# Attention's second product: native fp32 matmuls in place of three fp32r products

## The edit

Values and transposed probabilities are copied out of PSUM by ScalarE as plain fp32, where they were rounded to fp32r before. The low parts are no longer made. `attend` does one native fp32 matmul where it did three fp32r ones. What waited for the low parts now waits for ScalarE's copies.

```diff
-        v_hi = sb("v_hi", [P, NT, D], fp32r)
-        v_lo = sb("v_lo", [P, NT, D], fp32r)
+        v = sb("v", [P, NT, D])
...
-        pt_hi = [sb(f"pt_hi{g}", [P, sum(i + 1 for i in q), P], fp32r) for g, q in enumerate(GROUPS)]
-        pt_lo = [sb(f"pt_lo{g}", [P, sum(i + 1 for i in q), P], fp32r) for g, q in enumerate(GROUPS)]
+        pt = [sb(f"pt{g}", [P, sum(i + 1 for i in q), P]) for g, q in enumerate(GROUPS)]
...
-                act.activation(pt_hi[g][:, :, :], C[g % 2][:, 0:n * P].rearrange("p (n q) -> p n q", q=P),
-                               ACT.Copy).then_inc(pt_hi_a, 1)
+                act.activation(pt[g][:, :, :], C[g % 2][:, 0:n * P].rearrange("p (n q) -> p n q", q=P),
+                               ACT.Copy).then_inc(pt_a, 1)
...
-                act.activation(v_hi[:, HALF * h:HALF * (h + 1), :], A[h][:, :].rearrange("p (i d) -> p i d", d=D),
-                               ACT.Copy).then_inc(v_hi_a, 1)
+                act.activation(v[:, HALF * h:HALF * (h + 1), :], A[h][:, :].rearrange("p (i d) -> p i d", d=D),
+                               ACT.Copy).then_inc(v_a, 1)
...
                 if n == 0 and b > 0:
-                    pe.wait_ge(v_lo_d, 2 * (b - 1) + k + 1)
+                    pe.wait_ge(v_a, 2 * (b - 1) + k + 1)
...
                     if b == B - 2:
-                        pe.wait_ge(v_lo_d, 2 * B)
+                        pe.wait_ge(v_a, 2 * B)
...
             def attend(b, h):
-                pe.wait_ge(pt_lo_d, NG * b + 2 + h)
-                pe.wait_ge(v_lo_d, 2 * b + 1 + h)
+                pe.wait_ge(pt_a, NG * b + 2 + h)
+                pe.wait_ge(v_a, 2 * b + 1 + h)
                 for n in range(HALF):
                     i = HALF * h + n
                     g = pt_slot(i, 0)[0]
-                    mm = three(C[1 - h][:, n * D:(n + 1) * D],
-                               [lambda j, w=w: w[g][:, pt_slot(i, j)[1], :] for w in (pt_hi, pt_lo)],
-                               [lambda j, w=w: w[:, j, :] for w in (v_hi, v_lo)], range(i + 1))
+                    for j in range(i + 1):
+                        mm = pe.matmul(C[1 - h][:, n * D:(n + 1) * D], pt[g][:, pt_slot(i, j)[1], :], v[:, j, :],
+                                       start=(j == 0), stop=(j == i))
                 mm.then_inc(pv_pe, 1)
...
-            def low_v(b, h):
-                dve.wait_ge(v_hi_a, 2 * b + h + 1)
-                q = slice(HALF * h, HALF * (h + 1))
-                dve.tensor_tensor(v_lo[:, q, :], A[h][:, :].rearrange("p (i d) -> p i d", d=D), f(v_hi[:, q, :]),
-                                  ALU.subtract).then_inc(v_lo_d, 1)
...
-            def low_pt(b, g):
-                n = pt_hi[g].shape[1]
-                dve.wait_ge(pt_hi_a, NG * b + g + 1)
-                dve.tensor_tensor(pt_lo[g][:, :, :], C[g % 2][:, 0:n * P].rearrange("p (n q) -> p n q", q=P),
-                                  f(pt_hi[g][:, :, :]), ALU.subtract).then_inc(pt_lo_d, 1)
...
                 if live(i - 1):
                     row_max(i - 1, 2)
-                    low_v(i - 1, 0)
-                    low_v(i - 1, 1)
                     row_max(i - 1, 3)
-                    low_pt(i - 1, 0)
```

More of the change, by code:

```diff
@@ L165, in adaln_layer @@
         t_pe, t_hi_a, t_lo_d = sem("t_pe"), sem("t_hi_a"), sem("t_lo_d")
-        v_pe, v_hi_a, v_lo_d = sem("v_pe"), sem("v_hi_a"), sem("v_lo_d")
+        v_pe, v_a = sem("v_pe"), sem("v_a")
         sc_pe, max_d, exp_a = sem("sc_pe"), sem("max_d"), sem("exp_a")
-        pt_pe, pt_hi_a, pt_lo_d = sem("pt_pe"), sem("pt_hi_a"), sem("pt_lo_d")
+        pt_pe, pt_a = sem("pt_pe"), sem("pt_a")
         rden_d, pv_pe, y_d, x2_p = sem("rden_d"), sem("pv_pe"), sem("y_d"), sem("x2_p")
@@ L436, in exps, with copy_pt @@
                                accum_out=den[:, i:i + 1]).then_inc(exp_a, 1)
-            def round_pt(b, g):
-                n = pt_hi[g].shape[1]
+            def copy_pt(b, g):
+                n = pt[g].shape[1]
                 act.wait_ge(pt_pe, NG * b + g + 1)
@@ L450, in round_t, with copy_v @@
                 act.activation(t_hi[:, m, :], A[m][:, :], ACT.Copy).then_inc(t_hi_a, 1)
-            def round_v(b, h):
+            def copy_v(b, h):
                 act.wait_ge(v_pe, 2 * b + h + 1)
@@ L482, in step @@
                 if live(i - 1):
-                    round_v(i - 1, 0)
+                    copy_v(i - 1, 0)
                     exps(i - 1, 0)
                     exps(i - 1, 1)
-                    round_v(i - 1, 1)
+                    copy_v(i - 1, 1)
                     exps(i - 1, 2)
-                    round_pt(i - 1, 0)
-                    round_pt(i - 1, 1)
+                    copy_pt(i - 1, 0)
+                    copy_pt(i - 1, 1)
                     exps(i - 1, 3)
@@ L499, in step @@
                 if live(i - 1):
-                    round_pt(i - 1, 2)
+                    copy_pt(i - 1, 2)
                 if live(i - 2):
@@ L539, in _ @@
             relus(B - 3, 6)
-            round_v(B - 1, 0)
+            copy_v(B - 1, 0)
             exps(B - 1, 1)
             exps(B - 1, 2)
-            round_v(B - 1, 1)
-            round_pt(B - 1, 0)
+            copy_v(B - 1, 1)
+            copy_pt(B - 1, 0)
             exps(B - 1, 3)
-            round_pt(B - 1, 1)
+            copy_pt(B - 1, 1)
             relus(B - 3, 7)
@@ L549, in _ @@
             modulate(1, B - 2, 1)
-            round_pt(B - 1, 2)
+            copy_pt(B - 1, 2)
             for j in range(0, 7):
@@ L679, in transpose_p @@
                 else:
-                    pe.wait_ge(pt_lo_d, NG * b + 1)
+                    pe.wait_ge(pt_a, NG * b + 1)
                 for i in GROUPS[g]:
@@ L1014, in step @@
                     row_max(i - 1, 2)
-                    low_v(i - 1, 0)
-                    low_v(i - 1, 1)
                     row_max(i - 1, 3)
-                    low_pt(i - 1, 0)
                 if i == 1:
                     mod_columns(2, 1)
-                if live(i - 1):
-                    low_pt(i - 1, 1)
                 if live(i - 3):
@@ L1032, in step @@
                     recip(i - 1)
-                    low_pt(i - 1, 2)
                 if live(i + 1) and i > 0:
@@ L1110, in _ @@
             row_max(B - 1, 2)
-            low_v(B - 1, 0)
-            low_v(B - 1, 1)
             row_max(B - 1, 3)
-            low_pt(B - 1, 0)
             for j in range(5, 7):
                 accumulate(B - 3, j)
-            low_pt(B - 1, 1)
             accumulate(B - 3, 7)
@@ L1120, in _ @@
             weigh(B - 1, 0)
-            low_pt(B - 1, 2)
             end_aggregate(0)
```

## The program it belongs to

```python
h = _layernorm(x, axis=-1) * (1 + ca) + sa
q = h @ WQ
k = h @ WK
v = h @ WV
scores = jnp.einsum('bsd,btd->bst', q, k) / sqrt(256)
scores = jnp.where(causal, scores, -inf)
attention = softmax(scores)
x = x + ga * jnp.einsum('bst,btd->bsd', attention, v)    # the product that is changed
h = _layernorm(x, axis=-1) * (1 + cb) + sb
s = h @ Win + bin_                                       # (tokens, 64)
g = einsum('btmh,mh->btm', relu(s[..., None] * W1 + b1), W2) + b2
x = x + gb * (g @ Wout + bout)
```

## Baseline

| | before |
|---|---|
| median of 3 runs | 215.64 us (213.98 to 215.97) |
| profiled execution: its own time, its span | 215.16 us, 213.2 us |
| mean granted TensorE clock | 0.976 |
| TensorE matmul busy | 189.3 us (89%), 1190 instructions |
| TensorE weight load busy | 161.9 us (76%), 1190 instructions |
| VectorE busy | 168.4 us (79%), 398 instructions |
| ScalarE busy | 129.6 us (61%), 252 instructions |
| GpSimd busy | 112.4 us (53%), 141 instructions |

### Its profile

The page is one execution under the profiler, slowest core; times in us unless marked ns, Lnnn a source line. Parts: engine busy times, 40 slices in busy tenths (PEclk is TensorE's granted clock), DMA queues, the critical chain, the costliest instruction groups (busy, mean ns, idle before and its releaser), DMA issues. The chain is left out here.

```text
span 213.2 us, 3685 instructions
## 1 busy us (share of the span) xinstructions
PE 189.3 (89%) x1190; PEld 161.9 (76%) x1190; DVE 168.4 (79%) x398; ACT 129.6 (61%) x252; POOL 112.4 (53%) x141
## 2 busy tenths in 40 slices
PE   5599999999799999999999999999999997973724
PEld 4598898897689778976997699769977995742513
DVE  1323736988679998999899989998997798677983
ACT  2025249216777769575957595859485848687900
POOL 2502721386277829473937393739374234579830
PEclk9999999999999999999999999999999999998785
DMA  6951018005430001400200020002001100000222
GB/s 210 375 145 63 0 49 350 5 6 164 136 98 2 0 3 63 135 0 3 75 23 5 2 86 12 0 3 95 3 5 46 37 18 2 0 0 0 98 98 100
DMA packets 11638, 13.41 MB, mean 63 GB/s; under 512 B 1850, under 2 KB 10970, under 8 KB 11490
## 3 DMA queue, kind: packets, MB, share of 16 engines
q1 hardware_dynamic: 11044, 11.60, 16.1%
q10 hardware_dynamic: 576, 1.59, 2.0%
HBM read 8.96 MB, written 4.23 MB: 62 GB/s over the span
## 5 line engine op out<-in xcount | busy, mean ns | idle before, releaser
L921 DVE SCALAR_TENSOR_TENSOR acc<-relu,w2c,acc 128x512 f32<-128x512 f32 x49 | 45.8, 935 | 7.1 <-POOL acc L327 6.2
L314 POOL TENSOR_TENSOR xs<-xs,y 128x512 f32<-128x512 f32 x16 | 23.2, 1450 | 39.2 <-DVE y L914 39.2
L473 ACT ACTIVATE relu<-D,relu_bias,w1c 128x512 f32<-128x512 f32 x48 | 33.7, 787 | 6.7 <-PE D L703 6.7
L295 POOL TENSOR_SCALAR xn<-xs,negmean,rstd 128x256 f32<-128x256 f32 x60 | 35.6, 610 | 2.5 <-issue 2.2
L849 DVE BATCH_NORM_STATS2 stat<-xs 128x6 f32<-128x256 f32 x60 | 21.5, 408 | 5.4 <-DMA xs<-L_attn_x 4.3
L287 POOL TENSOR_TENSOR rstd<-veps,minus_half 128x4 f32<-128x4 f32 x15 | 15.3, 1020 | 19.5 <-DVE veps L861 19.4
L435 ACT ACTIVATE probs<-B,negmax 128x128 f32<-128x128 f32 (+3 forms) x32 | 16.8, 528 | 13.4 <-DVE negmax L890 13.4
L577 PE MATMUL C<-v_hi,pt_lo 128*128 128x256 f32 x80 | 23.3, 292 | 0.4 <-DVE pt_lo L896 0.3
L308 POOL TENSOR_TENSOR h_lo<-h_full,h_hi 128x512 fp32r<-128x512 f32 x8 | 10.6, 1323 | 23.8 <-ACT h_hi L428 23.8
L579 PE MATMUL C<-v_hi,pt_hi 128*128 128x256 f32 x80 | 22.6, 282 | 0.0
L578 PE MATMUL C<-v_lo,pt_hi 128*128 128x256 f32 x80 | 22.5, 281 | 0.0
(11 more groups left out here) (135 smaller groups left out, 526.8 us busy)
## 6 DMA issues: line engine op xcount, KB each, us to landing
xs<-L_attn_x SPq DMA_DIRECT2D x8, 512.0 KB, 3.7
out<-xs SPq DMA_DIRECT2D x14, 256.0 KB, 2.1
gates<-gate_scratch SPq DMA_DIRECT2D x1, 2048.0 KB, 7.3
wmod_sb<-L_wmod ACTq DMA_DIRECT2D x1, 1024.0 KB, 9.0
wmod_sb<-L_wmod ACTq DMA_DIRECT2D x1, 512.0 KB, 5.2
out<-xs SPq DMA_DIRECT2D x4, 128.0 KB, 1.9
wq<-L_attn_WQ SPq DMA_DIRECT2D x1, 256.0 KB, 4.5
wk<-L_attn_WK SPq DMA_DIRECT2D x1, 256.0 KB, 7.8
```

Of the source, the lines that this page charges most:

```text
L295: pool.tensor_scalar(xn[n][:, i, :], xs[:, b, i, :], negmean[n][:, i:i + 1], rstd[n][:, i:i + 1], ALU.add, ALU.mult).then_inc(xn_p[n], 1)
L314: pool.tensor_tensor(xs[:, b, q, :], xs[:, b, q, :], y[:, q, :], ALU.add).then_inc(x2_p, 1)
L473: act.activation(relu[j][:, :], expand_bank(b, 0)[:, :], ACT.Relu, bias=relu_bias[:, j:j + 1], scale=w1c[:, j:j + 1]).then_inc(relu_a, 1)
L921: dve.scalar_tensor_tensor(acc[b % 2][:, :], relu[j][:, :], w2c[:, j:j + 1], acc[b % 2][:, :], ALU.mult, ALU.add).then_inc(acc_d, 1)
```

## Forecast, written ahead of the run

TensorE and VectorE were both seen as nearly full, with TensorE's list some 20.3 us of a 21.3 us step. From 215.6 us, +5.6 for products, -3 for closed gaps, -1 in the tail gave 217.0 us, range 213.0 to 221.0 us.

## Timing with the edit

The edit cost 1.1% of the run time.

The changed kernel takes 217.28 us (median of 8 runs, 216.7 to 218.64), before took 214.12 us (8 runs, 213.84 to 215.97). The ratio is 1.0107, with a 95% interval of 1.0075 to 1.0139: slower by about 1%, clear of noise. The profiled execution has a span of 214.8 us, against 213.2 us before.

A forecast was written before the change was run, and what follows sets the result against it.

The forecast's parts named there:

- The products add 5.6 us in all: TensorE's 80 triples: each native product 0.07 us longer (0.43 against 0.36 us), 0.7 us a sample, 5.6 us for the kernel.
- Gaps give back 3 us and the tail 1 us: Over eight samples closed TensorE gaps return 3 us; VectorE's shorter list in the tail returns about 1 us.
- VectorE's relief closes 0.3 to 0.5 us of TensorE's gaps in each full step: Full steps: lighter VectorE closes 0.3 to 0.5 us of TensorE's gaps, against 0.7 us of longer products.
- the forecast's estimate of 1 us: Full steps: TensorE's list takes some 20.3 of 21.3 us, leaving about 1 us of gaps, part of them softmax round trips.
- In the first steps the cost counts whole: First steps: VectorE is not full there, so the 0.7 us of longer products per sample counts whole.
- VectorE's shorter list brings about 1 us in the tail: Tail: VectorE's list is 3 us shorter before the last sample's attention is weighed; about 1 us reaches the end.
- The other side: VectorE sets the step, and the kernel gets faster, 211.5 us: Full steps and tail: TensorE's gaps close entirely, tail gains all 3 us, 211.5 us; chance of over 1% faster 0.22.

## Afterwards

### Why the prediction came out right, and which term was given the wrong reason

The time was forecast as 217.0 us, between 213 and 221 us, slower; it is 217.28 us. The main cause of the slowdown is TensorE's own time: a native fp32 product of 256 columns takes it 0.43 us, three fp32r products take 0.36 us, and TensorE, with 20.75 us busy in a full step of 21.16 us, sets the pace in these steps, where 2.0 of the 2.8 us were paid. That the cost is TensorE's is shown by a run that changed the matmuls alone and left VectorE all its work: its four full steps take 86.64 us, those of the changed kernel 86.66 us, those before 84.62 us.

The Trainium skill, in "FP8 and Floating Point Precision" under "TensorE Precision Notes", says that true fp32 takes four passes through the array. The trace shows two records for each product, 0.43 us together; four passes would be 0.11 us each, an estimate from 0.43 us / 4, which is near the 0.12 us between the starts of fp32r products, but no run here counts the passes.

Point by point:

- *The products add 5.6 us in all.* Right: 14 records took 3.02 us, so a product takes 0.43 us, and 80 x 0.072 = 5.8 us.
- *Gaps give back 3 us and the tail 1 us.* From the first projection product on, the span grew by 2.82 us, so 5.76 - 2.82 = 2.94 us came back, where 4 us were forecast, and from other places: 1.2 us in the first steps, where nothing was expected, 0.8 us in the four full steps and 0.9 us behind them. That the time was met within 0.3 us is in part luck: the sum started from 215.6 us, the runs made later put before at 214.12 us, and the sum's terms give 217.2 us, written as 217. The ratio says +1.07%, the forecast +0.65%.
- *VectorE's relief closes 0.3 to 0.5 us of TensorE's gaps in each full step.* This is the step that failed. The size was near, about 0.3 us, but VectorE's relief did not close the gap. The longer products closed it themselves: the first 3 of a sample's 10 run shortly before a wait for a feed-forward sum, and TensorE, coming later, no longer met it; from these 3 products to the next projection it took 2.24 to 2.31 us before and 1.97 us after. With native products and no relief, this was 1.97 us too, and the step was as long as with both. With only these 3 products native and no relief, the step was as long as before (21.13 to 21.15 us). The other 7 products have no such wait behind them, and their 7 x 0.072 = 0.50 us is what a step pays. The gaps themselves were smaller than the forecast's estimate of 1 us: TensorE was busy 20.75 of 21.16 us.
- *In the first steps the cost counts whole.* It did not: 23 products would add 1.66 us there, the change added 0.49 us, and the matmuls alone 0.73 us. TensorE had waits there too that a later arrival swallowed, although all but one of its slices there read nines: behind the first 3 products of the second sample, the stretch to the next projection fell from 2.19 to 1.97 us, with the matmuls alone as with the whole change. About 0.2 us of the rest is a faster value projection, told below.
- *VectorE's shorter list brings about 1 us in the tail.* The right place, somewhat too much. Between the loop's last hidden layer and the tail's, the matmuls alone cost 0.64 us and the whole change 0.01 us, so the relief is worth 0.63 us there; a run without the low parts but still with three fp32r products (the relief alone) shortened the same stretch by 0.58 us, from 18.74 to 18.16 us. In TensorE's waits 0.4 us of it shows: a shorter wait for the softmax (0.9 us where 1.1 us stood) and none for a low part (0.2 us). In the last stretch to the end there is no gain: +0.28 us with the change, and +0.36 us with the relief alone, which has no longer product at all. The granted clock of that stretch is 0.83 before and 0.80 in these two; no run shows whether that is the reason.
- *The other side: VectorE sets the step, and the kernel gets faster, 211.5 us.* Refuted by the relief alone: VectorE's work in a step fell from 19.97 to 16.91 us, the step from 21.16 to 21.07 us, the time to 0.9968 of before (0.9939 to 0.9997).

Why relief bought so little is shown by one more run: without low parts and with two fp32r products in place of three, TensorE had 1.2 us less to do in a step, and the step fell by 0.35 us against the relief alone, to 20.72 us; the rest turned into waits. Counted from the starts in the two timelines, the stretch with the softmax grew by 0.5 us, and the one up to the end of the output products by 0.4 us, where the load for them starts right behind GpSimd's product of output weights and gates. So close under TensorE's list stands a chain that goes back and forth between TensorE, VectorE, ScalarE and GpSimd. The relief alone met the same: the wait for the feed-forward sum was gone, but TensorE, 0.3 us earlier, waited 0.2 us longer for the low part of the next sample's `h`. In this kernel most of a longer TensorE list is paid for (0.51 of 0.72 us), a shorter one returns about a third, and a lighter VectorE next to nothing in the full steps.

The balance of a full step is then 0.72 us for the products, 0.1 us for the value projection and the scores behind it, and 0.3 us less in the stretch with the wait: 0.51 us. Why the value projection changed stays open. Its 24 products take 2.91 us in the full steps of the changed kernel and 2.83 us before; in two of the first steps it is the other way round, 2.83 us in the changed kernel and 2.91 us before. The run with only 3 native products shows both times in its full steps, so neither belongs to the native products as such.

### What to carry to other kernels

Where two engines are both nearly full, find out which one sets the step before trading work between them, best with a run of each half of the change alone: here 3.0 us taken off VectorE (19.97 us busy in a step) was worth 0.1 us of the step, 0.7 us put on TensorE (20.75 us busy) cost 0.5 us. For the engine that sets the pace, look at what stands behind the instructions that grow: a wait there can swallow the growth, as it did for 3 of the 10 products here. And price a native fp32 matmul against its split by the distances between starts in the trace, not by the number of instructions: one product against three sounds like a gain, and here it took 0.43 us against 0.36 us.

### What the runs showed of the hardware

The start of an execution, up to the projection's first product, took from 20.52 to 22.49 us in these profiles, with no changed instruction in it. Part of this is TensorE's pace. Four transposes of `wq` took 1.12 us in the execution of before and in that with native matmuls alone, and 0.66 us in that of the changed kernel, in the timeline:

```profile
9.59 1.12 PE L597 MATMUL B<-ident,wq 128*128 128x128 f32 x4 [2.20 <-DMA wk<-L_attn_WK]
```

```profile
9.34 0.66 PE L595 MATMUL B<-ident,wq 128*128 128x128 f32 x4 [1.95 <-DMA wk<-L_attn_WK]
```

The granted clock does not always tell it: between 10 and 12 us, while such transposes ran at the slow pace, the profile of before reports 1.00, the upper of the clock's two levels, and that of the kernel with native matmuls alone 0.50, the lower one, for the same durations. The Trainium skill, in "TensorE: Matmul & The Clock Gate" under "Seeing it yourself", warns that the clock's trace events have been seen to be unreliable; these two profiles agree with the warning. So the start of a trace is better read by the durations of equal instructions, and two kernels are better compared from the first instruction behind it.
